# A fused vision-transformer layer on one NeuronCore: own slot orders for the first and the last group, probability transposes directly behind the content products, the Gelu table loaded ahead of v's copies

## The chip, the cores and the metric

The kernel runs on one core of a Trainium2 chip, written in Bass with hand-placed semaphores. The metric is device time in microseconds of the whole program, median of the runs, with everything resident in device memory at the start.

## The reference, cut to what matters

32 images of 64x64x3 are cut into patches of 8, 16 and 32 pixels, projected to 192 features (64 + 16 + 4 tokens and one class token: T = 85), and go through one attention block with relative positions and one Gelu feed-forward block, both with a residual.

```python
h = concat([cls_tok, patches_p @ W_p + b_p for p in (8, 16, 32)], axis=1)       # [32, 85, 192]
x = layernorm(h)
q, k, v = x @ Wq * 64 ** -0.5, x @ Wk, x @ Wv                 # 8 heads, K = 64, V = 96
content = einsum('bhtk,bhsk->bhts', q + r_w_bias, k)
rel = relative_shift(einsum('bhtk,rhk->bhtr', q + r_r_bias, pos_emb @ Wrk))
attn = softmax(content + rel, axis=-1)
h = h + einsum('bhts,bhsv->bhtv', attn, v).reshape(b, t, 768) @ Wo + bo
h = h + gelu(layernorm(h) @ in_weight.T + in_bias) @ out_weight                  # hidden 768
```

## The kernel before, in words

The 32 images are taken in NQ = 8 groups q = 0 to 7 of G = 4 images (340 tokens; dense products work on three token tiles of 114, 114 and 112). Ahead of the groups stand the patch projection and PROLOGUE, which makes q, k, v of group 0 and `rel` of its first two images. Behind them stands `tail`. A group is HALVES = 8 slots, two per image, one for each half of the heads. Every engine runs the same loop over slots (its `iteration`) and takes out of it its own part:

- TensorE (PE): in each slot in this order the weighted values of an earlier image (`weighted_values`, line 719, two slots' probabilities at once, three slots late, even slots only), `rel` of an image to come (L666, even slots), the content products of an image (`content`, L688, even slots), then the dense items of the slot in three parts 0, 1, 2, with the transposes of probabilities (`probs_transpose`, L709, two slots late) between part 1 and part 2.
- VectorE (DVE): copies one half of `rel`, sums the exponentials of the slot before (`prob_sums`), adds `rel` to the scores (`scores_add`, L1057, even slots, both halves), part 0 of the dense items, row maximum and subtraction (`scores_shift`), parts 1 and 2.
- ScalarE (ACT): copy of values out of PSUM (`outputs_copy`), the other half of `rel`, dense parts 0 and 1, the copy of the transposed probabilities (`probs_copy`), part 2, then the exponential (`exponentials`). Gelu and Exp lie in different tables. From group 1 on, `gelu_table` loads Gelu's at the end of slot GELU_SLOT - 1 = 4, the exponential of slot 4 is put off behind that of slot 5, and DVE's sums with it.
- GpSimd (POOL) scales the exponentials by 1/sum and computes the layernorms' rsqrt. SyncE (SP) issues the transfers in a fixed order: per group the skew of `rel` for images 2 and 3 (written to device memory and read back shifted by a row), the load of h two groups ahead, the move of v's tiles to per-image rows (`move_values`, which waits for ACT's copies of each tile), then the skew of `rel` for images 0 and 1 of the next group, then the store of the group before.

What dense item stands in which slot is the table PLAN: (slot, part) to a list of (kind, number). QUAD_OF says for which group: `xt`, `qk` (8 column chunks, each 5 products of 340 columns; even numbers are q and go to ACT, odd ones k and go to DVE), `v` (3 tiles in two halves) and `bias` work one group ahead, `norm1` two ahead, `wo` (3 tiles), `norm2`, `x2t`, `up` (6), `down` (3) one behind. So `planned` (L142) leaves out the items one group behind in group 0, and those ahead in group 7. The dense products before the softmax alternate between two PSUM banks (`pre_ps`), those behind it between two others (`post_ps`); a product waits until the one two back has been copied out. ACT, DVE and PE each work strictly through their own order.

Of the kernel before, what the change touches and what calls it, by code (L numbers as in the profile page):

```python
# [50 lines left out]
NQ = B // G  # L51
# [5 lines left out]
def whole_sixteens(a, b):  # L57
# [9 lines left out]
HALVES = 2 * G  # L67
# [43 lines left out]
LAG_SUMS, LAG_PROBS, LAG_VALUES = 1, 2, 3  # L111

GELU_SLOT = 5

PLAN = {
    (0, 0): [("xt", 0)],
    (0, 1): [("wo", 0)],
# [13 lines left out]
    (7, 0): [("down", 1), ("norm1", 1)],  # L133
    (7, 2): [("down", 2)],
}
QUAD_OF = {"norm1": 2, "xt": 1, "qk": 1, "v": 1, "bias": 1, "wo": -1, "norm2": -1, "x2t": -1, "up": -1, "down": -1}
PROLOGUE = ([("qk", 0, m) for m in range(2 * QM)] + [("rel", 0, 0)] + [("v", 0, j) for j in range(len(TILES))]
            + [("xt", 1, 0), ("rel", 0, 1)])
# [2 lines left out]

def planned(q, slot, part):  # L142

    return [(kind, q + QUAD_OF[kind], n) for kind, n in PLAN.get((slot, part), ())
            if 0 <= q + QUAD_OF[kind] < NQ and (kind != "xt" or q > 0)]


def rel_image(q, slot):
# [44 lines left out]
def build(nc, ins, out):  # L193
    with ExitStack() as ctx:
# [190 lines left out]
        def dense(work, q, slot, part):  # L385

            for kind, quad, n in planned(q, slot, part):
                if kind in work:
                    work[kind](quad, quad % 2, n)
# [190 lines left out]
        def _(pe):  # L580
# [221 lines left out]
            def iteration(q, par):  # L802
                for slot in range(HALVES):
                    weighted_values(lagged(q, par, slot, LAG_VALUES))
                    where = rel_image(q, slot)
                    if where is not None:
                        rel(where[0], where[0] % 2, where[1])
                    content(lagged(q, par, slot, 0))
                    dense(work, q, slot, 0)
                    dense(work, q, slot, 1)  # L810
                    probs_transpose(lagged(q, par, slot, LAG_PROBS))
                    dense(work, q, slot, 2)

            def tail(q, par):
# [23 lines left out]
        def _(act):  # L838
# [86 lines left out]
            def iteration(q, par):  # L925
                for slot in range(HALVES):
                    outputs_copy(lagged(q, par, slot, LAG_VALUES))
                    where = rel_image(q, slot)
                    if where is not None:
                        rel(where[0], where[0] % 2, where[1])  # L930
                    dense(work, q, slot, 0)
                    dense(work, q, slot, 1)
                    probs_copy(lagged(q, par, slot, LAG_PROBS))
                    dense(work, q, slot, 2)
                    if q > 0 and slot == GELU_SLOT - 1:
                        gelu_table()
                        continue
                    if q > 0 and slot == GELU_SLOT:
                        exponentials(lagged(q, par, slot - 1, 0))
                    exponentials(lagged(q, par, slot, 0))  # L940

# [57 lines left out]
        def _(dve):  # L999
# [57 lines left out]
            def scores_add(where):  # L1057

                if where is None or where[2] % 2:
                    return  # L1060
                n = image(where)[0]
                dve.wait_ge(rel_ld[n % REL_RING], REL_LANDED * (n // REL_RING + 1))
                for half in range(2):
                    dve.wait_ge(st_full[half], n + 1)
                    nc.vector.tensor_tensor(st_sb[:, half], s_ps[half][0:T, 0:HT].rearrange("p (h t) -> p h t", h=HH),  # L1065
                                            rel_sb[0:T, n % REL_RING, :, half, :], ALU.add).then_inc(st_evac[half], 1)
# [57 lines left out]

            def iteration(q, par):
                for slot in range(HALVES):
                    late_sums = q > 0 and slot == GELU_SLOT
                    where = rel_image(q, slot)
                    if where is not None:
                        rel(where[0], where[0] % 2, where[1])  # L1130
# [85 lines left out]
```

## Time and profile before

| | us |
|---|---|
| median of 3 runs | 458.1 (455.57 to 460.6) |
| the profiled execution | 456.3 |
| its span, first to last instruction | 453.7 |
| busy in the span: PE, DVE, ACT, POOL | 404.1, 243.1, 206.6, 91.0 |
| mean granted clock of TensorE | 0.962 of 2.4 GHz |

The page takes the span in 40 slices. The first three or so are the patch projection with its loads, then the prologue; group 0 begins at about 70 us, groups 1 to 6 follow from 107.7 to 387, group 7 to about 431 and the tail to the end. In the rows below a line number is that of the kernel as printed above, PEld is the load of weights ahead of a product, and what stands behind "<-" in square brackets is what the engine had been waiting for.

### The profile page before, as it was taken

The numbers are of one execution on the slowest core, as the hardware profiler recorded it, in microseconds if no ns is written. First come the engines' busy times: TensorE is split into PE (matmuls) and PEld (weight loads), VectorE is DVE, ScalarE is ACT, GpSimd is POOL, SyncE is SP. The second block draws the span as 40 slices with busy tenths as digits, with TensorE's granted clock in tenths as the row PEclk, the third lists the DMA queues.
The fourth block names the chain that finished last, engine by engine and source line by source line (L and its number), as shares of the span: only waits on it lengthen the run. The fifth ranks groups of instructions, "written<-read, shape, count | busy, mean of one in ns | idle before, by whom it ended". The sixth has DMA issues, their size and how long they took to land.

```text
span 453.7 us, 12179 instructions
## 1 busy us (share of the span) xinstructions
PE 404.1 (89%) x4968; PEld 370.6 (82%) x4968; DVE 243.1 (54%) x645; ACT 206.6 (46%) x416; POOL 91.0 (20%) x122
## 2 busy tenths in 40 slices
PE   3995877878999999999999999999999999879967
PEld 2994766767898989898988898989898989769856
DVE  0123235468463946395648664766567565673320
ACT  0022435543548354745474537454645466345421
POOL 3014303132121202130212121212121121121100
PEclk9998798986999999999999999999999999979989
DMA  7996045354153404431434234323432234310000
GB/s 262 377 316 212 0 98 130 74 146 103 31 124 88 107 23 118 104 88 39 105 95 96 52 98 102 90 60 75 119 91 65 52 99 100 84 43 2 27 0 23
DMA packets 43688, 44.47 MB, mean 98 GB/s; under 512 B 27008, under 2 KB 35728, under 8 KB 43632
## 3 DMA queue, kind: packets, MB, share of 16 engines
q1 hardware_dynamic: 42144, 42.72, 36.0%
q10 hardware_dynamic: 1456, 0.95, 0.8%
q8 instruction: 39, 0.64, 0.6%
q14 instruction: 17, 0.14, 0.1%
q0 software_dynamic: 32, 0.02, 0.1%
HBM read 20.11 MB, written 15.23 MB: 78 GB/s over the span
## 4 chain that ended last, share of the span: by engine, by line
PE 61%; ACT 12%; DVE 12%; issue 8%; DMA 4%; POOL 2%; SPq 0%; ACTq 0%; POOLq 0%; DVEq 0%
PE post_ps L755 11%; PE pre_ps L648 9%; PE pre_ps L662 9%; PE post_ps L782 6%; PE ot_ps L734 5%; PE post_ps L796 4%; PE s_ps L704 3%; PE pre_ps L681 3%; PE pt_ps L716 3%; PE pre_ps L679 2%; ACT qr_sb L856 2%; ACT arena_p L886 2%; DVE st_sb L1065 2%; DVE xn L1020 2%; PE pre_ps L605 2%
## 5 line engine op out<-in xcount | busy, mean ns | idle before, releaser
L546 POOL TENSOR_TENSOR arena_p<-arena_p,precip 85x340 f32<-85x340 f32 x64 | 47.9, 749 | 236.9 <-DVE precip L1086 234.7
L1084 DVE TENSOR_REDUCE psums<-arena_p 85x4 f32<-85x340 f32 x64 | 31.4, 491 | 51.6 <-ACT arena_p L886 51.4
L755 PE MATMUL post_ps<-w_o,arena_o 128*114 128x192 f32 (+1 forms) x288 | 51.8, 330 | 0.8 <-ACT arena_o L904 0.8
L796 PE MATMUL post_ps<-w_out,hid 128*114 128x192 f32 (+1 forms) x288 | 51.5, 330 | 0.7 <-ACT hid L916 0.7
L895 ACT COPY arena_p<-pt_ps 85x340 f32<-85x340 f32 x64 | 27.9, 437 | 52.8 <-PE pt_ps L716 52.2
L886 ACT ACTIVATE arena_p<-shifted 85x340 f32<-85x340 f32 x64 | 30.3, 484 | 46.7 <-DVE shifted L1075 46.6
L796 PEld LDWEIGHTS post_ps<-w_out,hid 128*114 128x114 f32 (+1 forms) x288 | 45.7, 178 | 1.6 <-ACT hid L916 1.0
L755 PEld LDWEIGHTS post_ps<-w_o,arena_o 128*114 128x114 f32 (+1 forms) x288 | 45.6, 178 | 1.6 <-issue 1.0
L679 PE MATMUL pre_ps<-p_sb,qr_sb 64*64 64x127 f32 x512 | 37.3, 286 | 3.5 <-DVE x_lo L1037 1.4
L1053 DVE COPY arena_r<-pre_ps 106x508 f32<-106x508 f32 x32 | 21.9, 684 | 33.6 <-PE pre_ps L681 33.6
L734 PE MATMUL ot_ps<-arena_p,arena_v 85*32 85x85 f32 x1536 | 36.6, 244 | 3.1 <-ACT arena_p L895 2.5
L734 PEld LDWEIGHTS ot_ps<-arena_p,arena_v 85*32 85x32 f32 x1536 | 30.1, 113 | 10.1 <-issue 7.2
L681 PE MATMUL pre_ps<-p_sb,qr_sb 64*42 64x127 f32 x512 | 36.7, 284 | 0.0
L679 PEld LDWEIGHTS pre_ps<-p_sb,qr_sb 64*64 64x64 f32 x512 | 29.3, 139 | 8.2 <-ACT q_sb L858 1.8
L1075 DVE TENSOR_TENSOR shifted<-st_sb,smax 85x340 f32<-85x340 f32 x64 | 34.1, 532 | 2.2
L1046 DVE COPY k_sb<-pre_ps 128x340 f32<-128x340 f32 x32 | 16.3, 510 | 34.8 <-PE pre_ps L648 34.8
L868 ACT COPY v_tiles<-pre_ps 114x384 f32<-114x384 f32 (+1 forms) x48 | 22.9, 479 | 23.1 <-PE pre_ps L662 23.1
L716 PE MATMUL pt_ps<-ident,arena_p 85*85 85x85 f32 x256 | 30.5, 242 | 2.5 <-ACT arena_p L895 1.3
L716 PEld LDWEIGHTS pt_ps<-ident,arena_p 85*85 85x85 f32 x256 | 29.2, 156 | 4.1 <-POOL arena_p L546 1.6
L916 ACT ACTIVATE hid<-post_ps,b_in 128x340 f32<-128x340 f32 x48 | 25.3, 538 | 15.6 <-PE post_ps L782 15.6
L1073 DVE TENSOR_REDUCE smax<-st_sb 85x4 f32<-85x340 f32 x64 | 31.6, 493 | 0.4
L648 PE MATMUL pre_ps<-x_hi,w_hi 128*128 128x340 f32 x64 | 24.5, 383 | 6.4 <-ACT q_sb L858 5.8
(110 smaller groups left out, 851.4 us busy)
## 6 DMA issues: line engine op xcount, KB each, us to landing
r_scratch<-arena_r SPq DMA_DIRECT2D x64, 127.0 KB
arena_r<-r_scratch SPq DMA_DIRECT2D x32, 212.5 KB
arena_v<-v_tiles SPq DMA_DIRECT2D x16, 240.0 KB
arena_v<-in_w SPq DMA_DIRECT2D x4, 576.0 KB, 10.6
arena_v<-v_tiles SPq DMA_DIRECT2D x16, 144.0 KB
arena_r<-in_pix SPq DMA_DIRECT2D x2, 768.0 KB, 7.7
r_scratch<-arena_r SPq DMA_DIRECT2D x32, 43.7 KB
out_h<-y_sb SPq DMA_DIRECT2D x16, 85.5 KB
```

What stands on the lines that cost most here:

```text
L546: nc.gpsimd.tensor_tensor(probn[:, buf], prob[:, buf], precip[:, buf].unsqueeze(2).to_broadcast([T, HH, T]), ALU.mult).then_inc(probn_done, 1)
L648: last = nc.tensor.matmul(bank[:, 0:NT], w[:, c:c + 128], x[:, :], start=(p == 0), stop=(p == len(passes_of) - 1))
L662: last = nc.tensor.matmul(bank[0:rows, 0:HH * VD], x[:, tok], w[:, c:c + HH * VD], start=(i == 0), stop=(i == len(passes_of) - 1))
L679: nc.tensor.matmul(bank[0:LATE_AT, w:w + RW], qr_sb[p:p + KD, par, hh, first:first + LATE_AT], p_sb[p:p + KD, hh, T - EARLY_T:T - EARLY_T ...
L681: last = nc.tensor.matmul(bank[LATE_AT:LATE_AT + LATE_T, w:w + RW], qr_sb[p:p + KD, par, hh, late:late + LATE_T], p_sb[p:p + KD, hh, 0:RW] ...
L716: last = nc.tensor.transpose(pt_ps[0:T, hh * T:(hh + 1) * T], probn[:, buf, hh, :], ident[0:T, 0:T])
L734: last = nc.tensor.matmul(ot_ps[row:row + 32, c * T:(c + 1) * T], v_sb[0:T, par, img, 2 * hh + half, v0:v0 + 32], pt_sb[:, buf, hh, :], st ...
L755: last = nc.tensor.matmul(bank[0:rows, 0:D], ot_sb[:, c, t0:t0 + rows], w_o[:, c, :], start=(c == 0), stop=(c == OC - 1))
L796: last = nc.tensor.matmul(bank[0:rows, 0:D], hid[:, m, t0:t0 + rows], w_out[:, m, :], start=(m == 0), stop=(m == MH - 1))
L886: nc.scalar.activation(prob[:, ring(where)], shifted[:, half], ACT.Exp).then_inc(exp_done, 1)
L1073: nc.vector.reduce_max(smax[:, half], st_sb[:, half], AX.X).then_inc(max_done, 1)
L1075: nc.vector.tensor_tensor(shifted[:, half], st_sb[:, half], smax[:, half].unsqueeze(2).to_broadcast([T, HH, T]), ALU.subtract).then_inc(sh ...
```

## The change

There are now three tables. PLAN stays for the middle groups, PLAN_FIRST is for group 0 and PLAN_LAST for group 7. `probs_ahead` puts the transposes of probabilities, and ACT's copies of them, in even slots directly behind content (on ACT: behind the copy of `rel`) and ahead of the dense items; odd slots and the slot behind Gelu's stay as before. The Gelu table is loaded between parts 0 and 1 of the slot ahead of Gelu's, which is slot 5 in the middle groups and slot 6 in the last. DVE's score add waits in addition for its own subtraction of the image before.

```diff
+PLAN_FIRST = {
+    (0, 0): [("qk", 0), ("qk", 1)],
+    (1, 0): [("qk", 2), ("qk", 3)],
+    (1, 2): [("qk", 4)],
+    (2, 0): [("qk", 5), ("qk", 6)],
+    (3, 0): [("qk", 7)],
+    (4, 0): [("v", 0)],
+    (5, 0): [("v", 1), ("bias", 0)],
+    (6, 0): [("v", 2)],
...
+PLAN_LAST = {
+    (0, 0): [("wo", 0)],
+    (1, 0): [("wo", 1)],
+    (2, 0): [("wo", 2), ("norm2", 0)],
+    (3, 0): [("norm2", 1)],
+    (5, 0): [("x2t", 0)],
+    (6, 0): [("up", 0), ("up", 1)],
...
+GELU_AT = {q: 5 for q in range(1, NQ - 1)} | {NQ - 1: 6}
...
+    plan = PLAN_FIRST if q == 0 else PLAN_LAST if q == NQ - 1 else PLAN
+    return [(kind, q + QUAD_OF[kind], n) for kind, n in plan.get((slot, part), ()) if q + QUAD_OF[kind] < NQ]
+
+
+def probs_ahead(q, slot):
+
+    return slot % 2 == 0 and slot != GELU_AT.get(q, HALVES) + 1
...
                     content(lagged(q, par, slot, 0))
+                    if probs_ahead(q, slot):
+                        probs_transpose(lagged(q, par, slot, LAG_PROBS))
                     dense(work, q, slot, 0)
                     dense(work, q, slot, 1)
-                    probs_transpose(lagged(q, par, slot, LAG_PROBS))
+                    if not probs_ahead(q, slot):
+                        probs_transpose(lagged(q, par, slot, LAG_PROBS))
                     dense(work, q, slot, 2)
...
+                    if probs_ahead(q, slot):
+                        probs_copy(lagged(q, par, slot, LAG_PROBS))
                     dense(work, q, slot, 0)
+                    if slot == GELU_AT.get(q, 0) - 1:
+                        gelu_table()
                     dense(work, q, slot, 1)
-                    probs_copy(lagged(q, par, slot, LAG_PROBS))
+                    if not probs_ahead(q, slot):
+                        probs_copy(lagged(q, par, slot, LAG_PROBS))
                     dense(work, q, slot, 2)
-                    if q > 0 and slot == GELU_SLOT - 1:
-                        gelu_table()
+                    if slot == GELU_AT.get(q, 0) - 1:
                         continue
-                    if q > 0 and slot == GELU_SLOT:
+                    if slot == GELU_AT.get(q, 0):
                         exponentials(lagged(q, par, slot - 1, 0))
                     exponentials(lagged(q, par, slot, 0))
...
                 for half in range(2):
+                    wait(dve, shifted_done[half], n)
                     dve.wait_ge(st_full[half], n + 1)
```

The order of ACT's instructions in slots 4 and 5 of a middle group, before. The copy into `arena_p` is that of the transposed probabilities, `x_hi`, `x_b` are the casts of x2t, `hid` the Gelus of `up`.

```order
L876 COPY arena_r<-pre_ps 106x4x127
L911 CAST x_hi<-post_ps 128x340
L911 CAST x_b<-post_ps 64x340
L868 COPY v_tiles<-pre_ps 112x384 x2
L895 COPY arena_p<-pt_ps 85x340
L921 ACT_TABLE_LOAD
L921 ACTIVATE warm<-neg_half 1x2
L916 ACTIVATE hid<-post_ps,b_in 128x340 x4
```

The same place in the changed kernel (its line numbers are about 33 higher):

```order
L909 COPY arena_r<-pre_ps 106x4x127
L928 COPY arena_p<-pt_ps 85x340
L944 CAST x_hi<-post_ps 128x340
L944 CAST x_b<-post_ps 64x340
L954 ACT_TABLE_LOAD
L954 ACTIVATE warm<-neg_half 1x2
L901 COPY v_tiles<-pre_ps 112x384 x2
L949 ACTIVATE hid<-post_ps,b_in 128x340 x4
```

The probability copy has moved from behind v's copies to ahead of the casts, and the table load with its warm-up from behind the probability copy to ahead of v's copies.

The order of ACT in the last group, slots 4 to 6, before; the first row is the copy of image 0's values:

```order
L904 COPY arena_o<-ot_ps 128x6x85
L911 CAST x_hi<-post_ps 128x340
L911 CAST x_b<-post_ps 64x340
L895 COPY arena_p<-pt_ps 85x340
L921 ACT_TABLE_LOAD
L921 ACTIVATE warm<-neg_half 1x2
L916 ACTIVATE hid<-post_ps,b_in 128x340 x4
L895 COPY arena_p<-pt_ps 85x340
L916 ACTIVATE hid<-post_ps,b_in 128x340 x2
L886 ACT_TABLE_LOAD
L886 ACTIVATE arena_p<-shifted 85x340 x2
L904 COPY arena_o<-ot_ps 128x6x85
```

The same place in the changed kernel, again from the copy of image 0's values on:

```order
L937 COPY arena_o<-ot_ps 128x6x85
L928 COPY arena_p<-pt_ps 85x340
L919 ACTIVATE arena_p<-shifted 85x340
L944 CAST x_hi<-post_ps 128x340
L944 CAST x_b<-post_ps 64x340
L954 ACT_TABLE_LOAD
L954 ACTIVATE warm<-neg_half 1x2
L928 COPY arena_p<-pt_ps 85x340
L937 COPY arena_o<-ot_ps 128x6x85
L928 COPY arena_p<-pt_ps 85x340
L949 ACTIVATE hid<-post_ps,b_in 128x340 x6
L919 ACT_TABLE_LOAD
```

The Gelus of the six `up` products stood ahead of the second copy of values (`arena_o`) and now stand behind it. An exponential stands between the probability copy and the casts, and the probability copy that was ahead of the table load is now behind it.

The order of ACT in the first group, slots 1 to 6, before, where `v_tiles` are v's copies and `arena_o` the copy of an image's values:

```order
L886 ACTIVATE arena_p<-shifted 85x340
L876 COPY arena_r<-pre_ps 106x4x127
L895 COPY arena_p<-pt_ps 85x340
L886 ACTIVATE arena_p<-shifted 85x340
L868 COPY v_tiles<-pre_ps 114x384 x2
L895 COPY arena_p<-pt_ps 85x340
L868 COPY v_tiles<-pre_ps 114x384 x2
L886 ACTIVATE arena_p<-shifted 85x340
L904 COPY arena_o<-ot_ps 128x6x85
L876 COPY arena_r<-pre_ps 106x4x127
L868 COPY v_tiles<-pre_ps 112x384 x2
L895 COPY arena_p<-pt_ps 85x340
```

And in the changed kernel, from the same copy of `rel` (`arena_r`, slot 2) on:

```order
L909 COPY arena_r<-pre_ps 106x4x127
L928 COPY arena_p<-pt_ps 85x340
L889 ACTIVATE qr_sb<-pre_ps,rr_bias 128x340
L891 ACTIVATE q_sb<-pre_ps,rw_bias 128x340
L919 ACTIVATE arena_p<-shifted 85x340
L928 COPY arena_p<-pt_ps 85x340
L919 ACTIVATE arena_p<-shifted 85x340
L937 COPY arena_o<-ot_ps 128x6x85
L909 COPY arena_r<-pre_ps 106x4x127
L928 COPY arena_p<-pt_ps 85x340
L901 COPY v_tiles<-pre_ps 114x384 x2
L919 ACTIVATE arena_p<-shifted 85x340
```

Three of the eight `qk` chunks (one of them here, as `qr_sb` and `q_sb`) now stand in slots 2 and 3, and the copies of v's first tile have moved from slot 3 into slot 4, behind the first copy of values; those of the other two tiles follow in slots 5 and 6.

## Rows read from the trace of the kernel before

**Rows 1.** The page's head: span and instructions.

```profile
span 453.7 us, 12179 instructions
```

**Rows 2.** The waits view: us in total, times, longest.

```profile
PEld post_ps L782 <- ACT hid L916: 7.3, 6, 1.2
...
PE pre_ps L634 <- ACT arena_r L876: 1.8, 5, 0.4
```

**Rows 3.** Windows of first and last group: length, busy PE, PEld, DVE, ACT, POOL, clock.

```profile
70.00:107.70 37.70, 30.49 (x440) 25.99 (x433) 23.50 (x56) 15.23 (x33) 10.53 (x12) 0.86 0.47 115
387.10:431.00 43.90, 38.63 (x543) 35.39 (x534) 24.98 (x66) 20.00 (x39) 7.73 (x11) 0.92 0.16 37
```

**Rows 4.** Chain of waits in two middle groups: start, us, what.

```profile
213.75 1.03 PE ot_ps L734 x48
215.80 0.77 PE s_ps L704 x16
...
218.70 0.30 PE pt_ps L716 x4
219.01 1.98 PE post_ps L755 x12
...
232.94 1.81 PE post_ps L782 x10
...
279.50 1.81 PE post_ps L782 x10
```

**Rows 5.** Timeline of ACT, a middle group: start, us, instruction, idle before.

```profile
228.10 0.44 ACT L911 CAST x_hi<-post_ps 128x340 fp32r<-128x340 f32 x1 [0.57 <-PE post_ps L767]
...
230.13 0.48 ACT L868 COPY v_tiles<-pre_ps 112x384 f32<-112x384 f32 x1 [0.39 <-PE pre_ps L662]
230.51 0.44 ACT L895 COPY arena_p<-pt_ps 85x340 f32<-85x340 f32 x1
230.97 1.28 ACT L921 ACT_TABLE_LOAD   x1
...
232.37 0.94 ACT L916 ACTIVATE hid<-post_ps,b_in 128x340 f32<-128x340 f32 x2
```

**Rows 6.** Timeline of PE at the third up product of that group.

```profile
232.94 0.42 PE L782 MATMUL post_ps<-x_hi,w_hi 128*128 128x340 f32 x1 [0.94 <-ACT hid L916]
```

**Rows 7.** Timeline of PE in the first group and the next.

```profile
70.33 1.45 PE L704 MATMUL s_ps<-k_sb,q_sb 64*85 64x85 f32 x16
...
103.94 1.93 PE L734 MATMUL ot_ps<-arena_p,arena_v 85*32 85x85 f32 x48 [1.27 <-ACT arena_p L895]
...
109.34 1.11 PE L634 MATMUL pre_ps<-ident,xn 114*128 114x114 f32 x6 [0.20 <-issue]
```

**Rows 8.** Timeline of ACT: the exponential of the first group's last slot.

```profile
107.80 0.49 ACT L886 ACTIVATE arena_p<-shifted 85x340 f32<-85x340 f32 x1 [3.92 <-DVE shifted L1075]
```

**Rows 9.** Timeline of SP's queue behind the first group's last v copy.

```profile
95.27 3.83 SPq L442 DMA_DIRECT2D arena_v<-v_tiles  x5
99.21 0.80 SPq L453 DMA_DIRECT2D r_scratch<-arena_r  x2
...
102.52 0.78 SPq L461 DMA_DIRECT2D arena_r<-r_scratch  x2
```

**Rows 10.** A window after reads of skewed rel, columns as rows 3.

```profile
81.00:82.00 1.00, 0.35 (x6) 0.15 (x8) 0.51 (x1) 0.83 (x3) 0.00 (x0) 1.00 0.92 200
```

**Rows 11.** Timeline of PE in the last group.

```profile
407.45 0.62 PE L782 MATMUL post_ps<-x_hi,w_hi 128*128 128x340 f32 x1 [1.60 <-DVE x_lo L1110]
...
422.90 1.10 PE L734 MATMUL ot_ps<-arena_p,arena_v 85*32 85x85 f32 x48
```

**Rows 12.** Timeline of DVE in the last group: the normalization of h.

```profile
402.45 1.38 DVE L1020 TENSOR_SCALAR x<-h,ln_mv,ln_rstd 114x192 f32<-114x192 f32 x3 [0.65 <-POOL ln_rstd L537]
```

**Rows 13.** The page's costliest groups: shapes, count, busy us, mean ns, idle before.

```profile
L1084 DVE TENSOR_REDUCE psums<-arena_p 85x4 f32<-85x340 f32 x64 | 31.4, 491 | 51.6 <-ACT arena_p L886 51.4
...
L1075 DVE TENSOR_TENSOR shifted<-st_sb,smax 85x340 f32<-85x340 f32 x64 | 34.1, 532 | 2.2
```

More of the change, by code:

```diff
@@ L111 @@
 LAG_SUMS, LAG_PROBS, LAG_VALUES = 1, 2, 3
-GELU_SLOT = 5
 PLAN = {
@@ L135 @@
 }
+PLAN_FIRST = {
[7 more added lines that the diff above has]
+    (6, 0): [("v", 2)],
+    (6, 1): [("norm1", 0)],
+    (7, 0): [("norm1", 1)],
+}
+PLAN_LAST = {
[5 more added lines that the diff above has]
+    (6, 0): [("up", 0), ("up", 1)],
+    (6, 1): [("up", 2), ("up", 3)],
+    (6, 2): [("up", 4), ("up", 5)],
+    (7, 0): [("down", 0)],
+    (7, 1): [("down", 1)],
+    (7, 2): [("down", 2)],
+}
+GELU_AT = {q: 5 for q in range(1, NQ - 1)} | {NQ - 1: 6}
 QUAD_OF = {"norm1": 2, "xt": 1, "qk": 1, "v": 1, "bias": 1, "wo": -1, "norm2": -1, "x2t": -1, "up": -1, "down": -1}
@@ L142, in planned @@
 def planned(q, slot, part):
-    return [(kind, q + QUAD_OF[kind], n) for kind, n in PLAN.get((slot, part), ())
-            if 0 <= q + QUAD_OF[kind] < NQ and (kind != "xt" or q > 0)]
+    plan = PLAN_FIRST if q == 0 else PLAN_LAST if q == NQ - 1 else PLAN
+    return [(kind, q + QUAD_OF[kind], n) for kind, n in plan.get((slot, part), ()) if q + QUAD_OF[kind] < NQ]
+def probs_ahead(q, slot):
+    return slot % 2 == 0 and slot != GELU_AT.get(q, HALVES) + 1
 def rel_image(q, slot):
@@ L1126, in iteration @@
                 for slot in range(HALVES):
-                    late_sums = q > 0 and slot == GELU_SLOT
+                    late_sums = slot == GELU_AT.get(q, HALVES)
                     where = rel_image(q, slot)
```

## The prediction

> **What bounds the kernel now.** First the page's head [rows 1]: the span is 453.7 us in an execution that took 456.3, so 2.6 us lie outside the span; the median of the three runs is 458.1. TensorE (PE) is the bound wherever its slices are full. So I looked for the places where PE waits, with the waits view [rows 2] and the windows of the first and of the last group [rows 3]; then the chain of waits for the prices of whole blocks of PE work [rows 4], and the timelines around each pause.
>
> The six middle groups (q = 1 to 6) are alike, 46.6 us each (the same two ups start at 232.94 and at 279.50 [rows 4]). In [rows 2] the reader is to see two pauses that occur about once per group: the first `up` product waits for ScalarE's (ACT's) Gelu, 7.3 us in 6 times, and the transposes of xn wait for ACT's copy of `rel`, 1.8 us in 5 times. The first and last groups are different: there each image has too little dense work to cover the softmax chain, PE is busy for 30.5 of 37.7 us and 38.6 of 43.9 us, and the granted clock averages 0.86 and 0.92 [rows 3], which at two levels (2.4 and 1.2 GHz) means 10.6 and 7.0 us at the lower one.
>
> Prices at the upper clock, from [rows 4]: values of an image 1.03, content 0.77, four transposes 0.30, one tile of `wo` 1.98 (one of `down` has as many products), two `up` products in a row 1.81; `rel` fills the 1.02 between the end of values (213.75 + 1.03) and content (215.80).
>
> **The middle groups.** [Rows 5] is ACT in slots 4 and 5 before. The x_hi cast starts at 228.10, the last v copy at 230.13, then the probability copy (230.51), the table load (230.97, 1.28 us), a warm-up, and only at 232.37 the first Gelu; PE's third `up` starts at 232.94 after 0.94 us idle [rows 6]. In the new order the probability copy and the load come ahead of v's copies. The transposes now run in front of x2t, so x2t and its casts are about 0.35 later: probability copy 228.1, casts 228.5 and 228.8, load 229.2 to 230.5, warm-up to 230.7, v copies 230.6 and 231.0 (they were ready at 229.3 and 230.1), first Gelu at 231.4, third `up` at 232.0. That is 0.94 earlier. The pause does not vanish: `up` 0 and 1 end at 231.85. v's copies are about 1.3 late; behind them waits SP, which moves v's third tile and then skews the next group's `rel`. In the middle groups that skewed tile is wanted only 18 us later, so I price it at nothing; without that slack it would cost its 1.3.
>
> The Trainium skill, "ScalarE: Activation LUTs", section "What ACT_TABLE_LOAD costs", says that a load takes 1283 ns and a switch of set 2.66 us with its drain. By that figure v's copies would not start before 231.9, nearly nothing would be gained, and the sum would be that of rival B below. The trace does not bear the drain out here: the load starts 0.02 after the copy ends and the Gelu follows 1.40 after the load's start [rows 5].
>
> The 0.30 of transposes moved ahead of xt in slot 0 covers the pause of about 0.35 there. But the next release on PE (`qk` 2) hangs on ACT's exponential of slot 0, which hangs on VectorE (DVE), so most is lost at once; the bounds are 0 and 0.36 (1.8/5), and I take 0.15, since exponential and copy were close together. Sum: 6 x (0.94 + 0.15) = 6.5 us saved, between 5.5 and 7.5.
>
> The extra wait of DVE's score add is on an event of its own engine one slot back: 0. If each of the 64 cost an issue step of 0.02 us, 1.3 us would be spread over DVE, which PE covers in the middle.
>
> **The first group.** Before, content of image 0 starts at 70.33 and the next group's xt transposes at 109.34 [rows 7]. The eight `qk` all stand in slot 1 and images 2 and 3 are nearly bare. With five `qk` in image 0, three in image 1, two tiles of v in image 2 and one in image 3, I walked the four engines slot by slot with the durations above: content starts at 70.3, 80.0, 86.9, 94.7 (before 70.3, 82.9, 91.1, 99.7), and the values of image 2, which started at 103.94 [rows 7], start at 98.95. ACT's exponential of slot 7, which started at 107.80 behind DVE's norm1 [rows 8], starts at 102.75, and xt could begin at 104.3: 5.0 us earlier.
>
> What is late next is SP's queue. It moves v's tiles to v_sb in order and only then skews `rel` of the next group. Before, the last v copy ended at 94.4, the last five moves took 3.83 us, the skew's writes began at 99.21 and its reads at 102.52, 3.31 after [rows 9]; the reads take some 2.2 more to land (my estimate: of a like pair issued at 79.9 the traffic ran at 200 GB/s in 81 to 82 and was then over [rows 10]). New, v's last copies are in slot 6 and end at 98.1; four moves at 0.77 bring 101.2, the writes 101.3, the reads 104.6, landed 106.8. DVE's add for the next group would be ready for them at 104.0, so about 2.8 us of the 5.0 are waited out; of that DVE's wait PE has 0.4 covered by `wo`. I take 2.6 saved. Bounds: 1.0 if the pause before xt (102.1 to 105) sends the clock down for `wo` and `qk`, 5.0 if the tile is there in time.
>
> **The last group.** Before, the ups start at 407.45, values of image 2 at 422.90 [rows 11]; from content 0 (387.84) that is 35.1 us. New, by the same walk: two `wo` tiles lie in image 0, so content 1 is at 396.0 (was 394.8), `wo` 2 ends at 399.1. The copy for values 0 stands behind ACT's exponential of slot 2, that behind DVE's work on `wo` 2: values 0 at 402.25. Then a chain without PE: sums 0.65 (0.49 and the reciprocal), normalization of h 1.38 [rows 12], max and shift 0.95, exponential 0.5, sums 0.7, add 0.9 (two), max and shift 1.0, exponential 0.5, x2t casts 0.8, Gelu load and warm-up 1.48, copy 0.45 (single operations: [rows 5, 8, 13]): 9.3 us from 401.85, so values 1 at 411.15. The six ups, which before filled just this wait, now come after it: content 412.2, transposes, ups 413.3 to 418.5, 0.75 for the last Gelu, three `down` and a transpose block 6.25: values 2 at 425.5. At the full clock that is 2.6 us later than 422.90, and all behind it moves with it (30.8 us to the end).
>
> From 405.1 to 411.15 PE has 0.3 us of work. In the old run pauses of 1 to 2 us near 403 were followed by the lower clock until 410.7 (the average of [rows 3] is made of this); after this longer pause I expect it too, now over values, content and the first ups instead of over waits. What the lower level costs: the 48 products of values took 1.93 there, against 1.03 [rows 4, 7]. If 4.8 us of the stretch lie in it, 2.4 are lost; bounds 0 and 3.6. Sum for the last group: 2.6 + 2.4 = 5.0 us lost, between 2.6 and 6.2.
>
> **Sum.** -6.5 - 2.6 + 5.0 = -4.1 us against the profiled execution: 456.3 becomes 452.2. That execution is 1.8 us under the median, so in medians 458.1 - 4.1 = 454.0.
>
> **Rivals.** (A) The two ends go well: the skewed tile is no bound (5.0 saved) and the last group keeps its clock (2.6 lost): -6.5 - 5.0 + 2.6 = -8.9, 449.2 us. For it: my landing time is an estimate and the clock's fall is not certain. Against: both must hold. (B) The table move gives nothing, because v's copies, pushed behind the load, hold the Gelu as long as before: 6 x 0.15 = 0.9, so -0.9 - 2.6 + 5.0 = +1.5, 459.6 us. Its condition is that the first Gelu still starts after 232; against it, the load took 1.28 us and the Gelu followed at once [rows 5], so that two v copies at 0.48 fit before 231.5. (It is what the drain of the Trainium skill's "ScalarE: Activation LUTs", "What ACT_TABLE_LOAD costs", would do.) (C) Slower: in the last group the clock stays at the lower level from values 1 to the last `down`, 13.5 us of PE work that take 13.5 more instead of 2.4: +7.0, 465.1 us. It decides once more than 11 us of that stretch lie at the lower level; before, PE came back after 7 us with fuller work, which speaks against it.
>
> **How the numbers follow.** Forecast 0.55, A 0.24, B 0.13, C 0.08. About 1% (4.6 us) is what a measurement of this kernel can tell from no change. The forecast's own bounds run from -9.9 (all terms at their best) to -0.3 (all at their worst); with the terms independent most of it lies between -7 and -1.5, and I give a third of it to beyond -4.6. Faster: 0.18 + 0.23 = 0.41. Slower: C, 0.08. The rest, 0.51, within 1%. The range takes A's value and stops short of B's: 449.5 to 459.2.
>
> **What would show it.** Right: the third `up` of each middle group with under 0.3 us idle before it; groups of 45.5 us; the xt of group 1 near 105 to 106 with DVE's add waiting for a DMA; values 1 of the last group behind ACT's Gelu load, with PE idle some 4 us ahead of it, and content 0 to values 2 longer than 35.1 us. Wrong: a first Gelu that still starts over 4 us after x_hi's cast; an add that does not wait in group 1; a last group as short as before.

## The result, and the profile after

| | before | after |
|---|---|---|
| median | 456.09 us (454.27 to 460.6, 20 runs) | 452.81 us (450.43 to 455.61, 20 runs) |
| ratio | | 0.9925, interval 0.9908 to 0.9942 |
| the profiled execution, its span | 456.3, 453.7 | 453.28, 451.5 |
| mean granted clock | 0.962 | 0.955 |

The kernel is 0.75% faster, 3.4 us by the ratio; 4.1 were forecast. (The forecast of 454.0 us stood on a median of three executions, 458.1; twenty give 456.09.) The span is 2.2 us shorter. Cut at events on TensorE that both traces have (content 0 is a group's first content product; "third qk" is the third of the eight `qk` chunks in group 1, behind xt, a tile of `wo` and two chunks), the span divides like this:

| us | before | after | difference | forecast |
|---|---|---|---|---|
| start to content 0 of group 0 | 70.33 | 70.76 | +0.43 | 0 |
| to the third qk of group 1 | 44.25 | 42.82 | -1.43 | -2.6 |
| to content 0 of group 7 | 273.26 | 266.39 | -6.87 | -6.5 |
| to values 2 of group 7 | 35.06 | 39.98 | +4.92 | +5.0 |
| to the end | 30.80 | 31.55 | +0.75 | 0 |

These are one profile of each kernel. In all profiles of this case the opening, whose code is always the same, took 69.4 to 72.0 us, so that the first row is no effect of the change; what the second row is worth is told below.

The page's head and slices after. Slices 35 to 37 of 40 (384 to 418 us) are the last group; PE's share falls to 7 tenths in two of them, and PEclk to 5 in the second:

```profile
span 451.5 us, 12210 instructions
...
PE   2995878887999999999999999999999999779967
...
PEclk9999797996999999999999999999999999958969
```

The waits view, for [rows 2]: the wait of the ups for ACT's Gelu has shrunk from 7.3 us in 6 times to 1.7, that of xt for ACT's copy is gone, and others have come: DVE's two waits for SP's transfers of `rel` (group 1), with PE's wait for DVE's copy behind them, and a longer one of values for the copied probabilities (5.9 us against 2.5):

```profile
PE ot_ps L764 <- ACT arena_p L928: 5.9, 5, 3.1
...
PE pre_ps L664 <- DVE arena_r L1090: 3.1, 1, 3.1
...
DVE arena_r L1090 <- DMA r_scratch<-arena_r: 1.8, 1, 1.8
PEld post_ps L812 <- ACT hid L949: 1.7, 6, 0.3
DVE st_sb L1103 <- DMA arena_r<-r_scratch: 1.6, 1, 1.6
```

The windows of [rows 3], at the same times. The changed kernel is 5.6 us further on at the end of the first and 7.9 us at the start of the second, so they do not hold the same work:

```profile
70.00:107.70 37.70, 30.19 (x473) 26.52 (x467) 25.07 (x59) 17.46 (x39) 11.37 (x13) 0.91 0.44 108
387.10:431.00 43.90, 35.26 (x428) 31.79 (x424) 20.78 (x59) 17.75 (x34) 6.38 (x11) 0.84 0.09 21
```

Windows from content 0 to values 2 of the last group, before and after, hold the same 385 products. PE is busy for 2.3 us more in the changed kernel, at a mean granted clock of 0.83 instead of 0.90:

```profile
387.84:422.90 35.06, 30.59 (x385) 28.06 (x381) 22.60 (x59) 16.46 (x33) 6.98 (x10) 0.90 0.17 40
```
```profile
379.97:419.95 39.98, 32.85 (x385) 29.85 (x381) 22.56 (x59) 17.26 (x33) 7.06 (x10) 0.83 0.15 35
```

**A middle group.** The timeline of ACT at the place of [rows 5]:

```profile
224.91 0.44 ACT L928 COPY arena_p<-pt_ps 85x340 f32<-85x340 f32 x1 [0.59 <-PE pt_ps L746]
225.25 0.44 ACT L944 CAST x_hi<-post_ps 128x340 fp32r<-128x340 f32 x1
...
226.04 1.28 ACT L954 ACT_TABLE_LOAD   x1
227.34 0.20 ACT L954 ACTIVATE warm<-neg_half 1x2 f32<-1x2 f32 x1
227.45 0.82 ACT L901 COPY v_tiles<-pre_ps 112x384 f32<-112x384 f32 x2
228.18 1.17 ACT L949 ACTIVATE hid<-post_ps,b_in 128x340 f32<-128x340 f32 x2
```

The first Gelu now follows x_hi's cast by 2.93 us (before 232.37 - 228.10 = 4.27), with load and v's copies in the interval in which ACT used to wait. The third `up` starts at 228.76, the moment the Gelu lets it.

**The first group.** In the chain of waits, where the first group hands over to group 1, v's moves, the writes of the skew, DVE's copy of `rel`, xt and a slow `wo` stand (12 products in 3.85 us; at the upper clock 1.98 [rows 4]). The copy waits because the writes have not yet left its buffer; xt waits for the copy, which frees its bank:

```profile
101.31 0.73 SPq L472
...
103.52 2.06 DMA r_scratch<-arena_r
105.59 0.70 DVE arena_r L1090
106.43 1.36 PE pre_ps L664 x6
107.79 3.85 PE post_ps L785 x12
```

SP's queue and the DVE operation that its last transfer releases, which answer to [rows 9]: v's moves, the writes, the reads, and the add 2.95 us after the reads were issued:

```profile
91.54 10.50 SPq L472 DMA_DIRECT2D arena_v<-v_tiles  x12
102.14 0.96 SPq L483 DMA_DIRECT2D r_scratch<-arena_r  x2
103.15 0.72 SPq L485 DMA_DIRECT2D r_scratch<-arena_r  x2
105.59 0.78 SPq L491 DMA_DIRECT2D arena_r<-r_scratch  x2
```
```profile
108.54 0.93 DVE L1103 TENSOR_TENSOR st_sb<-s_ps,arena_r 85x340 f32<-85x340 f32 x2 [1.64 <-DMA arena_r<-r_scratch]
```

**The last group.** PE around [rows 11], then ACT ahead of values 1:

```profile
394.37 1.37 PE L764 MATMUL ot_ps<-arena_p,arena_v 85*32 85x85 f32 x48 [2.71 <-issue]
...
399.07 0.87 PE L746 MATMUL pt_ps<-ident,arena_p 85*85 85x85 f32 x4
403.08 1.93 PE L764 MATMUL ot_ps<-arena_p,arena_v 85*32 85x85 f32 x48 [3.14 <-ACT arena_p L928]
404.94 1.45 PE L734 MATMUL s_ps<-k_sb,q_sb 64*85 64x85 f32 x16
```
```profile
401.21 1.28 ACT L954 ACT_TABLE_LOAD   x1
402.50 0.20 ACT L954 ACTIVATE warm<-neg_half 1x2 f32<-1x2 f32 x1
402.62 0.41 ACT L928 COPY arena_p<-pt_ps 85x340 f32<-85x340 f32 x1
```

PE waits 2.71 and 3.14 us, and all that it does between 395.1 and 408.6 runs at the lower level: values in 1.93 instead of 1.03, content in 1.45 instead of 0.77 [rows 4].

### The profile page after: what moved, and what is told of

The parts are those of the page before. It is cut to its first block, busy times and chain, and to the rows that moved or that the text cites. A ratio compares the mean times of both kernels' runs of the same rounds, so it can differ in the third digit from the quotient of the medians.

```text
span 451.5 us, 12210 instructions
## 1 busy us (share of the span) xinstructions
PE 406.3 (90%) x4968; PEld 373.0 (83%) x4968; DVE 243.0 (54%) x645; ACT 206.3 (46%) x416; POOL 91.2 (20%) x122
## 3 DMA queue, kind: packets, MB, share of 16 engines
q1 hardware_dynamic: 42144, 42.72, 36.2%
## 4 chain that ended last, share of the span: by engine, by line
PE 77%; DVE 7%; ACT 6%; DMA 4%; issue 3%; SPq 1%; ACTq 0%; POOL 0%; POOLq 0%; DVEq 0%
PE post_ps L826 11%; PE post_ps L812 9%; PE pre_ps L692 9%; PE pre_ps L678 9%; PE post_ps L785 9%; PE ot_ps L764 7%; PE s_ps L734 5%; PE pt_ps L746 4%; PE pre_ps L711 4%; PE pre_ps L709 3%; ACT qr_sb L889 2%; PE pre_ps L635 2%; DMA arena_r<-in_pix 2%; ACT q_sb L891 2%; PE post_ps L635 1%
## 5 line engine op out<-in xcount | busy, mean ns | idle before, releaser
L1122 DVE TENSOR_REDUCE psums<-arena_p 85x4 f32<-85x340 f32 x64 | 31.3, 490 | 46.4 <-ACT arena_p L919 46.4
L785 PEld LDWEIGHTS post_ps<-w_o,arena_o 128*114 128x114 f32 (+1 forms) x288 | 47.8, 184 | 1.0 <-issue 1.0
L764 PE MATMUL ot_ps<-arena_p,arena_v 85*32 85x85 f32 x1536 | 36.2, 243 | 8.6 <-ACT arena_p L928 5.9
L928 ACT COPY arena_p<-pt_ps 85x340 f32<-85x340 f32 x64 | 28.0, 437 | 30.8 <-PE pt_ps L746 30.2
L709 PE MATMUL pre_ps<-p_sb,qr_sb 64*64 64x127 f32 x512 | 36.1, 280 | 4.0 <-DVE x_lo L1074 1.4
L711 PE MATMUL pre_ps<-p_sb,qr_sb 64*42 64x127 f32 x512 | 35.5, 278 | 0.0
L709 PEld LDWEIGHTS pre_ps<-p_sb,qr_sb 64*64 64x64 f32 x512 | 28.2, 135 | 8.6 <-DVE x_lo L1074 1.6
L1103 DVE TENSOR_TENSOR st_sb<-s_ps,arena_r 85x340 f32<-85x340 f32 x64 | 29.6, 503 | 5.8 <-PE s_ps L734 3.9
L746 PE MATMUL pt_ps<-ident,arena_p 85*85 85x85 f32 x256 | 32.6, 251 | 0.0
L746 PEld LDWEIGHTS pt_ps<-ident,arena_p 85*85 85x85 f32 x256 | 28.0, 159 | 3.1 <-POOL arena_p L576 0.4
```

What stands on the lines that cost most here:

```text
L709: nc.tensor.matmul(bank[0:LATE_AT, w:w + RW], qr_sb[p:p + KD, par, hh, first:first + LATE_AT], p_sb[p:p + KD, hh, T - EARLY_T:T - EARLY_T ...
L711: last = nc.tensor.matmul(bank[LATE_AT:LATE_AT + LATE_T, w:w + RW], qr_sb[p:p + KD, par, hh, late:late + LATE_T], p_sb[p:p + KD, hh, 0:RW] ...
L746: last = nc.tensor.transpose(pt_ps[0:T, hh * T:(hh + 1) * T], probn[:, buf, hh, :], ident[0:T, 0:T])
L764: last = nc.tensor.matmul(ot_ps[row:row + 32, c * T:(c + 1) * T], v_sb[0:T, par, img, 2 * hh + half, v0:v0 + 32], pt_sb[:, buf, hh, :], st ...
L785: last = nc.tensor.matmul(bank[0:rows, 0:D], ot_sb[:, c, t0:t0 + rows], w_o[:, c, :], start=(c == 0), stop=(c == OC - 1))
```

## The experiments

Three questions: is the last group's loss its order, its clock, or both; what holds the first group back; how the middle's gain divides. All ratios are to the kernel before, run on the same chip beside the kernel in question.

**1. The last group by the middle table.**

```diff
-GELU_AT = {q: 5 for q in range(1, NQ - 1)} | {NQ - 1: 6}
+GELU_AT = {q: 5 for q in range(1, NQ)}
-    plan = PLAN_FIRST if q == 0 else PLAN_LAST if q == NQ - 1 else PLAN
+    plan = PLAN_FIRST if q == 0 else PLAN
```

> The changed kernel with the last group in the middle groups' order (Gelu in slot 5). Theory: the last group's own order costs 4.9 us from content 0 to values 2 (39.98 in the changed kernel, 35.06 before), so this one needs 34 to 35 us there, the span is about 446.5 us, and the ratio to before is 0.980 to 0.984. Rival (the last group is long because TensorE's clock happened to fall there): the stretch stays near 40 us or varies with the clock alone, ratio 0.990 to 0.993.

448.46 us, ratio 0.9811 (0.9778 to 0.9844). Content 0 to values 2 of group 7 took 34.42 us (379.46 to 413.88) against 39.98, and nothing ahead of it changed. PLAN_LAST costs 5.6 us here, its lower clock included.

**2. One table in all groups**, with transposes ahead and the early Gelu table kept (PLAN also in group 0).

> The old table in all groups, with the transposes ahead and the Gelu load ahead. Theory: only the middle groups' gain is left (6.9 us from group 1's third qk product to group 7's content 0, a little more for the same moves in group 7): ratio 0.983 to 0.986, 1.0 to 2.0 us behind the run with only the last group put back. Rival (the first group's order brings the 5.0 us that its xt came earlier): 5 us behind that run, ratio 0.993 to 0.995.

447.9 us, ratio 0.9811 (0.9778 to 0.9844), the same as experiment 1. Content 0 of group 1 came 36.2 us after that of group 0, against 31.3 with PLAN_FIRST; but from there the third qk took 6.8 us instead of 11.5. The sums are 43.03 and 42.77. So the first group's own order moves 5 us of waiting to another place, and the equal ratios, of which each stands for six executions, say that it is worth nothing that these runs can show.

**3. The table load alone** (as 2, and `probs_ahead` always false).

> The old table in all groups, transposes in their old place, only the Gelu load moved ahead of v's copies. Theory: the load is worth 0.94 to 1.1 us in each of seven groups, the transposes 0.15 to 0.3, so this one gains 6 to 7 us of the 7 to 8: ratio 0.985 to 0.988; the third up product waits under 0.3 us; xt still waits 0.35 us for ACT's rel copy. Rival (the transposes ahead bring most): ratio over 0.993.

450.97 us, ratio 0.9873 (0.9828 to 0.9918). The middle groups take 45.61 us each (content 0 of groups 3 and 7 at 199.60 and 382.05). Before it was 46.56 [rows 4], in the changed kernel 45.33 (198.66 to 379.97, four groups). The earlier table load is worth 0.95 a group, the transposes ahead 0.28.

This run is also a control for the first group. From content 0 of group 0 to the third qk of group 1 its order on every engine is that of the kernel before, with DVE's added wait as the only difference, and yet it took 42.45 us instead of 44.25. Of these 1.8 us 1.5 lie between content 2 and content 3 of group 0. The windows of that stretch, before and here (columns as in [rows 3]):

```profile
91.12:99.71 8.59, 7.19 (x119) 6.19 (x115) 5.64 (x11) 3.65 (x8) 2.87 (x3) 0.81 0.54 143
```
```profile
92.50:99.57 7.07, 5.66 (x118) 4.93 (x115) 5.65 (x11) 3.15 (x8) 2.87 (x3) 1.00 0.54 140
```

The granted clock was 0.81 in the one and 1.00 in the other. So the profile of the kernel before holds 1.5 us of lower clock that its code does not bring in every execution.

**4. SP's skew of `rel` ahead of v's moves, in group 0.**

```diff
                 if q + 1 < NQ:
+                    if q == 0:
+                        skew(q + 1, 0)
                     move_values(q + 1, (q + 1) % 2)
-                    skew(q + 1, 0)
+                    if q > 0:
+                        skew(q + 1, 0)
```

> The changed kernel, but in group 0 SynE's queue skews rel of the next group's image 0 ahead of v's moves. Theory: v's moves hold the skewed tile back; without that DVE's score add of group 1 does not wait for a DMA (1.64 us in the changed kernel), ACT's and DVE's rel copies not either (0.86 and 1.85), xt is 1 us or more earlier and the third qk product of group 1 1.5 to 3 us earlier: ratio 0.986 to 0.990. Rival (the waits are covered by wo, or the clock's fall sets the pace): ratio 0.991 to 0.994.

450.01 us, ratio 0.9863 (0.9827 to 0.9899). The tile is there before it is wanted; the timeline of DVE shows the same add as above without a wait:

```profile
101.57 0.68 DVE L1093 COPY arena_r<-pre_ps 106x508 f32<-106x508 f32 x1
102.85 0.93 DVE L1106 TENSOR_TENSOR st_sb<-s_ps,arena_r 85x340 f32<-85x340 f32 x2
```

The third qk stands 37.6 us behind content 0, not 42.8. Of these 5.2 us only 3.7 belong to the edit: content 0 of group 1 to the third qk went from 11.5 to 7.8. The other 1.5 are in group 0, where PE, ACT and DVE have the same order in both: here content 1 follows content 0 by 8.7 us, there by 10.3, because the clock was at its upper level in that execution's opening and not in the other's (below). And the 3.7 hold some clock too, since `wo` took 2.12 us here and 3.85 there.

**5. Both repairs together.**

> The changed kernel with both repairs at once: the last group goes by the middle table (Gelu slot 5), and in the first group SP skews rel of the next group's image 0 ahead of v's moves. Theory (the two terms are independent, one at each end of the program): the skew takes 5.2 us out of the stretch from content 0 to the third qk chunk of group 1 (42.8 to 37.6), the last group's table takes 5.6 us out of content 0 to values 2 of group 7 (40.0 to 34.4); span 440 to 441.5, ratio to the kernel before 0.970 to 0.975. Rival (the time won at the skew is given back in group 1, where SP's moves of v are later): ratio 0.980 to 0.983, as with either repair alone.

445.19 us, ratio 0.9782 (0.9746 to 0.9818), span 442.8. The last group's part came in full (34.36 us), the first group's not: content 0 of group 1 to the third qk took 9.5 us, against 7.8 in experiment 4 with the same code. On PE:

```profile
105.02 0.78 PE L667 MATMUL pre_ps<-ident,xn 114*128 114x114 f32 x6 [1.95 <-ACT arena_r L912]
105.64 3.72 PE L788 MATMUL post_ps<-w_o,arena_o 128*114 128x192 f32 x12
```

After that pause of 1.95 us `wo` ran at the lower clock; in experiment 4 it took 2.12 us behind a pause of the same 1.95. With the slow `wo` the early skew is worth 2.0 us of this stretch (11.5 to 9.5). Neither expectation held in its numbers: the two repairs do add (their ratios alone would make 0.975, just inside the interval), but one of them depends on where the clock stands.

**6. The middle table everywhere, with the skew first.**

> One table (PLAN) in all groups, transposes ahead and Gelu table ahead kept, and SP's skew of the next group's image 0 ahead of v's moves in group 0. What the first group's own table is worth once the skewed tile is no longer the bound. Theory (the table moves PE's last work of group 0 forward by 5 us, and only SP's queue hid it): this kernel is 4 to 5 us slower than the one with the first group's table and the same skew, ratio 0.980 to 0.985, with the third qk chunk of group 1 some 42 us behind content 0. Rival (the first table is worth nothing with either order, the early skew alone does it): third qk chunk 37.6 to 38.5 us behind content 0, ratio 0.970 to 0.975.

447.71 us, ratio 0.9819 (0.9799 to 0.984); third qk 42.1 us behind content 0. Against experiment 2 the early skew does nothing, as it should where the tile was never late. Against experiment 5, PLAN_FIRST is now worth 1.3 us of this stretch in the profiles and 2.5 us of the medians, though the intervals still overlap. The table alone and the skew alone give next to nothing; what is gained, as far as it is shown, comes with both.

**7. POOL's add of b_o two slots later.** In the changed kernel's first group DVE's subtraction at 93.01 took 2.14 us instead of 0.51, beside POOL's add of 1.41 us:

```profile
93.01 2.14 DVE L1113 TENSOR_TENSOR shifted<-st_sb,smax 85x340 f32<-85x340 f32 x1
```
```profile
93.37 1.41 POOL L558 TENSOR_TENSOR h_bo<-h_in,b_o 128x576 f32<-128x576 f32 x1
```
```diff
-    (5, 0): [("v", 1), ("bias", 0)],
+    (5, 0): [("v", 1)],
-    (7, 0): [("norm1", 1)],
+    (7, 0): [("norm1", 1), ("bias", 0)],
```

> The changed kernel with POOL's add of b_o to h in the first group in slot 7 instead of slot 5. Theory (DVE's subtraction at 93.0 took 2.14 us instead of 0.51 because POOL's big add ran beside it, and v's last copy and with it the skew were 1.2 us late by it): the subtraction takes 0.5 to 0.6, v's last copy ends near 97.7, the third qk chunk of group 1 comes 1.0 to 1.6 us earlier after content 0 (42.8 to 41.2-41.8), ratio 0.989 to 0.991. Rival (the subtraction was long for another reason, or the add stretches another DVE operation on the same path in slot 7): no change, 42.6 to 43.0, ratio 0.9925.

454.12 us, ratio 0.9946 (0.992 to 0.9972): no gain. The subtraction took 0.77, so its length was POOL's doing. ACT's exponential had waited 1.6 us for it, but without it v's last copy came only 0.3 us sooner (27.7 us behind content 0 instead of 28.0, SP's writes 31.1 instead of 31.4), as ACT then waited for PE. In its new place the add met the normalization of xn, which takes 1.38 by itself:

```profile
102.40 2.74 DVE L1057 TENSOR_SCALAR xn<-h_in,ln_mv,ln_rstd 114x192 f32<-114x192 f32 x3 [0.64 <-POOL ln_rstd L567]
```
```profile
103.04 1.40 POOL L558 TENSOR_TENSOR h_bo<-h_in,b_o 128x576 f32<-128x576 f32 x1
```

This longer normalization is on the path: in the chain of waits it leads over subtraction, exponential and copy of `rel` to xt, which stands 35.6 us behind content 0 as before the edit (35.7).

```profile
102.40 2.74 DVE xn L1057 x3
...
106.99 0.59 ACT arena_r L909
...
107.67 0.78 PE pre_ps L664 x6
```

The second case of the expectation came. The third qk did come at 41.9 us instead of 42.8, inside neither of its two ranges, but `wo` (3.1 us in the chain instead of 3.85) and the opening (10.0 instead of 10.3) make that difference.

**8. Extra products in the last group's pauses.** 16 products of 340 columns behind slot 3 and 22 behind slot 5, into a PSUM bank that nobody reads any more.

```diff
+            def filler(count):
+                if not count:
+                    return
+                bank, uses = pre_at(("rel", NQ - 1, G - 1, 0))
+                wait(pe, pre_evac[bank], uses)
+                for _ in range(count):
+                    nc.tensor.matmul(pre_ps[bank][:, 0:NT], w_hi[:, 0:128], w_hi[:, 0:NT], start=True, stop=True)
...
                     dense(work, q, slot, 2)
+                    if q == NQ - 1:
+                        filler(FILL.get(slot, 0))
```

> The changed kernel, with 16 extra products of 340 columns on PE behind slot 3 of the last group and 22 behind slot 5, written to a bank that nobody reads: PE works through the two pauses of 2.7 and 3.5 us ahead of values 0 and values 1. They are worth 0.15 us each at the upper clock, so they should end about when the pauses do. Theory (2.4 of the last group's 4.9 us are the lower clock, the rest is order): granted clock 1.00 from content 1 to values 2, content 0 to values 2 of group 7 in 37.3 to 38 us instead of 40.0, ratio 0.986 to 0.989. Rival (the order of ACT's work alone costs the 4.9, the clock is covered by waits): 39.5 to 40 us, ratio 0.992 or more. Third case: the fillers end late and delay values 1 by up to 1 us.

451.66 us, ratio 0.9904 (0.9879 to 0.993), content 0 to values 2 in 38.92 us. The third case: the clock still fell behind an unfilled pause of 1.78 us ahead of slot 5's transposes, and the 22 products took 5.21 us, 1.5 past the probabilities that values 1 needs.

**9. The same with all three pauses filled** (16, then 9 between x2t and slot 5's transposes, then 21).

> The changed kernel with extra products on PE in all three pauses of the last group: 16 behind slot 3 as before, 9 between x2t's transposes and those of slot 5, 21 behind slot 5. In the run with 16 and 22 the clock still fell after an unfilled pause of 1.8 us ahead of slot 5's transposes, the 22 took 5.2 us instead of 3.4 and held values 1 back by 1.5. Theory (lower clock and order each hold about half of the last group's loss): clock 1.00 from content 1 to values 2, no filler late, content 0 to values 2 of group 7 in 37.2 to 37.7 us against 40.0, ratio 0.987 to 0.990. Rival (the loss is all order): over 39 us, ratio 0.992.

449.73 us, ratio 0.9855 (0.9823 to 0.9886). PE in this stretch:

```profile
395.68 1.64 PE L840 MATMUL pre_ps<-w_hi 128*128 128x340 f32 x9
397.70 0.53 PE L748 MATMUL pt_ps<-ident,arena_p 85*85 85x85 f32 x4 [0.39 <-POOL arena_p L578]
398.02 3.50 PE L840 MATMUL pre_ps<-w_hi 128*128 128x340 f32 x21
401.71 1.10 PE L766 MATMUL ot_ps<-arena_p,arena_v 85*32 85x85 f32 x48 [0.18 <-ACT arena_p L942]
402.74 0.84 PE L736 MATMUL s_ps<-k_sb,q_sb 64*85 64x85 f32 x16
```

Values 1 starts 23.13 us after content 0, as without the fillers (23.11), but everything around it runs at the upper clock: content 0 to values 2 took 37.48 us. The last group's loss of 4.92 is thus 2.4 of order (37.48 - 35.06) and 2.5 of clock (39.98 - 37.48). This takes the last group before as it was, with its own lower clock (0.90 on average). Where both run at the upper clock throughout, PLAN_LAST's 37.48 stand against 33.05 of the middle table in experiment 11: by that measure the order costs 4.4. The ratio is below what was expected; 1.5 us of the span's gain are the opening's clock again (content 1 at +8.7).

**10. A filler ahead of xt of group 1** (18 products), nothing else.

> The changed kernel with 18 extra products of 340 columns on PE ahead of xt of group 1, where it was idle for 3.1 us, and nothing else. Which part of the first group's missing gain is the clock: theory (the pause, not the late skewed tile alone, made wo of group 0 take 3.9 us instead of 2.1, and the first qk chunks of group 1 run at the lower level): clock 1.00 from 103 to 113, third qk chunk of group 1 some 41.0 to 41.6 us behind content 0 instead of 42.8, ratio 0.988 to 0.990. Rival (those products were waiting for DVE's add anyway, which waits for the skewed tile, so their speed is covered): 42.5 to 43, ratio 0.9925.

452.07 us, ratio 0.9902 (0.9864 to 0.9939). `wo` took 2.12 us instead of 3.85, yet content 0 of group 1 to the third qk took 11.2 us instead of 11.5, since DVE's add still waits:

```profile
106.55 0.93 DVE L1109 TENSOR_TENSOR st_sb<-s_ps,arena_r 85x340 f32<-85x340 f32 x2 [1.65 <-DMA arena_r<-r_scratch]
```

The rival holds in that place: the 1.7 us of slow `wo` were covered by the wait for the tile. The 40.95 us from content 0 of group 0 look like the theory's 41.0 to 41.6, but 1.5 of the gain are once more the opening, which this edit does not touch: experiment 9, with the same opening and no filler here, took 40.83.

**11. Both repairs and fillers in four pauses** (ahead of xt of group 1, ahead of the first `up` of group 7, ahead of and behind the tail's x2t).

> The version with both repairs (skew of rel first, last group by the middle table), plus extra products of 340 columns on PE in its pauses: 12 ahead of xt of group 1, 17 between x2t and the first up of group 6's feed-forward, 20 ahead of and 5 behind x2t of the tail. Without them wo and the first qk of group 1 (3.7 us for 12 products instead of 2.1), five ups of the last group and six of the tail ran at the lower clock. Theory (what the clock takes at the ends, it takes from the path): 3 to 4 us less than the version without fillers, span near 439, ratio 0.970 to 0.973. Rival (these stretches are covered by other waits): no gain, ratio 0.978. Third case: the fillers, where the clock has already fallen, run late themselves: up to 2 us slower than without.

439.51 us, ratio 0.9625 (0.9591 to 0.966), the fastest of all. Against experiment 5 the span is 4.0 us shorter: 1.7 from content 0 of group 1 to the third qk (9.5 to 7.8), 1.3 in the last group (34.36 to 33.05) and 1.4 behind it (30.8 to 29.4), less 0.3 ahead; the medians differ by 5.7, more than was expected. With the tile early, the same `wo` that gave nothing in experiment 10 is on the path:

```profile
103.14 2.11 PE L843 MATMUL post_ps<-w_hi 128*128 128x340 f32 x12
105.31 0.78 PE L667 MATMUL pre_ps<-ident,xn 114*128 114x114 f32 x6
105.93 2.12 PE L788 MATMUL post_ps<-w_o,arena_o 128*114 128x192 f32 x12
```

## Why the prediction came out as it did

**The middle groups** were forecast at 6.5 us and gave 6.9. The table load's 0.94 a group measured 0.95 (experiment 3): probability copy and load fit into ACT's wait, v's copies behind them hid. The transposes ahead measured 0.28, where the 0.15 was a middle between 0 and 0.36; three quarters of the cover of xt's pause are kept rather than half. Rival B fell: the load starts 0.01 us after the cast ends, the warm-up 0.02 after the load, and v's copy 1.41 after the load's start (226.04, 227.45), with no room for the drain that the Trainium skill, "ScalarE: Activation LUTs", "What ACT_TABLE_LOAD costs", adds.

**The first group** is the term that was mis-sized: 2.6 forecast, 1.4 in the profiles. Its mechanism, the tile that SP skews only behind v's moves, was the right one. What failed is "I take 2.6 saved". Measured from content 0, the writes were issued at 31.4 us (forecast 31.0), the reads at 34.8 (34.3), and DVE's add started 2.95 us later where the estimate was 2.2: 37.8 instead of 36.5, which is the miss of 1.2. The landing is a size that was wrong, as it took 2.9 to 3.1 us in each profile whose add waited for it. The rest goes with the clock of group 0: in experiment 9, the same code there, the clock stayed up, the writes were issued at 29.9, the add started at 36.4 and the third qk stood at 40.8. The walk also left out a wait that comes sooner: ACT's and DVE's copies of `rel` stand until the writes have left their buffers, and xt behind them, so that xt came 35.7 us behind content 0 and not 34.0.

Nor are the 1.4 us shown to be a gain of the change. Experiment 3 took 42.5 us with the order of the kernel before, so the 44.3 that it is measured from hold 1.5 of lower clock. With PLAN_FIRST and the skew in its old place the stretch took 40.8 to 43.3 us (the changed kernel and experiments 1, 8 and 9, with the same code in it), with the middle table 43.0 and 42.5 (experiments 2 and 3). Single profiles cannot tell the two orders apart; the equal medians of experiments 1 and 2 can, within their intervals, and give the credit to neither. So the table's 5 us were waited out, as far as these runs show. The bound of 1.0, which took the slow `wo` for the reason, named the wrong cause: `wo` was slow and stands in the chain, but behind that late tile it cost 0.4 (experiment 10). The 5.0 of rival A was right as a potential: with the tile early and the clock kept at `wo` the stretch takes 37.6 to 39.2 us.

That the sum of 4.1 came so near has some luck in it: the two terms that the profiles bear out make 2.0 us (6.9 - 4.9), the ratio says 3.4 (2.6 to 4.2), and which stage the 1.4 between them belong to, no run here shows.

**The last group** was forecast at +5.0, 2.6 of order and 2.4 of clock; it measured +4.92, 2.4 and 2.5 (experiment 9). The steps of the walk held: values 1 wait behind ACT's Gelu load, PE's pause ahead of them is 3.14 us (some 4 were expected), and the ups no longer fill it. Rival C did not come: the lower level lasted some 13.6 us, to 408.7, and PE was busy for 10.3 of them, but only 5.5 lie behind the start of values 1, where rival C asked for over 11. The slow products ahead of it were covered by the chain on DVE and ACT, for values 1 start 23.1 us behind content 0 at either clock (experiment 9).

**The two ends**, priced at nothing, came out 0.43 and 0.75 longer. Neither shows an effect of the change. The tail's code is unchanged, and in the profiles in which it is unchanged it took 30.8 to 32.0 us. The granted clock averages 0.94 in it before and 0.89 after, and PE is busy for 22.5 and 23.4 us, which goes with the 0.75; but one tail at 0.95 took 32.0 (experiment 1), and that stays open. This, with the first group's 1.2, outweighs the middle's 0.4 and makes the 2.2 us of span out of the forecast 4.1. The signs "third up under 0.3 us idle", "groups of 45.5" and "DVE's add waiting for a DMA" came; "xt near 105 to 106" came at 106.4.

The added wait of DVE's score add stands in every kernel of the experiments, so its cost was not measured by itself.

## What to carry to other kernels

- An order that brings one engine's work forward is worth only what the next queue allows: follow the moved work to the transfer it starts and the one behind it, and change both together (PLAN_FIRST alone 0; with the early skew 1.3 us of its stretch and 2.5 of the medians, whose intervals overlap).
- Where PE has little to do, an item moved away from a pause costs twice, once as a wait and once as the clock of what follows (2.4 and 2.5 us here). Write both in separate terms.
- A stage's gain that is read from one profile of each kernel needs a control in which that stage's code is unchanged: here the control "gained" 1.8 us, more than the 1.4 that were to be explained.
- A pause on the path with no real work to put into it can be filled with products nobody reads; fit their number to the pause, leave no gap between, and expect nothing where another wait ends later.

## What the runs showed of the hardware

**The opening's clock differs between executions whose code is the same up to there.** With PLAN_FIRST, content 1 followed content 0 by 8.7 us in three profiled kernels, by 9.2 in one and by 10.0 to 10.3 in five, though the code up to there is the same. The windows from 67 to 75 us, of the changed kernel and of experiment 10 (columns as in [rows 3]):

```profile
67.00:75.00 8.00, 7.05 (x87) 5.93 (x79) 2.38 (x5) 3.61 (x6) 3.62 (x2) 0.57 0.56 133
```
```profile
67.00:75.00 8.00, 6.53 (x100) 5.49 (x100) 4.08 (x8) 4.46 (x9) 3.65 (x2) 1.00 0.59 138
```

PE pauses of 0.8 to 1.4 us precede it in both kinds, and the clock fell in one and not in the other. It makes 1.5 us of difference between two profiles, and a fall further on in group 0 the 1.5 us of experiment 3's control, so stages have to be compared one by one and not by their sum.

**A DVE operation can wait inside its own duration for POOL.** The subtraction went from 0.51 to 2.14 and the normalization from 1.38 to 2.74 beside POOL's add of 1.4 us (experiment 7), and to 0.77 beside its smaller multiply. The Trainium skill, "SBUF — State Buffer", section "SBUF: two separate sides", says that VectorE and GpSimd share a pair of ports, and that a GpSimd instruction and a VectorE one with two SBUF inputs, or in a mode that uses two ports, lock each other out for a whole instruction. The trace agrees for the subtraction, which reads two tiles in SBUF: between 2.14 and 0.77 lie 1.37 us, and POOL's add takes 1.41. The normalization grew by 1.36 in the same way; in which mode it runs no run here shows.
